# B and C rows loaded in groups of four, B a group ahead of C; sums three slots behind the scans, gates at slots 20 and 6

## What was changed

The rings keep eight buffers, and a load brings four rows in place of two. The order in the queue becomes B of group g, then C of group g-1, across the unit's border too. The identity matmuls follow the scans by three slots in place of four. The gate of the first sixteen states of a half moves from slot 21 to slot 20, that of the second sixteen from slot 5 to slot 6 of the next half. The store of B and C moves from slot 22 to slot 20.

```diff
--- before.py
+++ after.py
@@ -28,19 +28,19 @@
 DVE_TAPS = (4, 5, 6, 7, 8)
 EXP_LN = "natural_log_exp_and_others"
 
-RING, RGRP = 8, 2
+RING, RGRP = 8, 4
 NGRP = RING // RGRP
 DEEP = 8
-LEAD_DRV, LEAD_EXP, LAG = 1, 6, 4
+LEAD_DRV, LEAD_EXP, LAG = 1, 6, 3
 DBANKS, DU_BANK, Y_BANK, W_BANK, V_BANK = 3, 3, 4, 5, 7
 
 F_Z, F_ZC, F_CONV, F_SILU, F_BC, F_BCC, F_DT, F_ABS, F_E, F_LN = 0, 1, 2, 7, 8, 9, 10, 11, 12, 14
 F_X1, F_X2, F_DTS = 13, 17, 19
-B_YZ, B_OUTP, B_YMC, B_YVAR, B_YRSTD, B_YN = LAG + 1, 9, 10, 11, 13, 15
+B_GATE, B_OUTP, B_YMC, B_YVAR, B_YRSTD, B_YN = (20, 6), 9, 10, 11, 13, 15
 B_FC1, B_GELU, B_FC1L, B_FC2, B_XI, B_XK = 18, 20, 21, 24, 26, 29
 U_HAT, U_MEAN, U_SQ, U_VAR, U_RSTD, U_XG, U_XN, U_XN1 = 2, (3, 5), (4, 6), 7, 8, (11, 30), 13, 31
 U_WOUT, U_FIN, U_RES = 29, 31, 3
-S_LOADX, S_STORE, S_SHIFT = 0, 22, (28, 40)
+S_LOADX, S_STORE, S_SHIFT = 0, 20, (28, 40)
 
 
 def exists(u):
@@ -288,19 +288,25 @@
 
             sp.wait_ge(s_c, 1)
 
-            def load_bc(u, g):
+            def load_ring(u, g, w):
+                rep, loaded, used = ((brep, q_bload, q_drv), (crep, q_cload, q_prod))[w]
                 q = g * RGRP
                 j, c, n = q // NQ, q // NS % 2, q % NS
                 r = g % NGRP
-                if q % NQ == 0:
+                if q % NQ == 0 and w == 0:
                     sp.wait_ge(p_bcst, 16 * (2 * u + j + 1))
                     sp.sem_inc(q_turn, 1)
-                for rep, loaded, used, w in ((brep, q_bload, q_drv, 0), (crep, q_cload, q_prod, 1)):
-                    if not (isinstance(u, int) and u == 0 and q < RING):
-                        sp.wait_ge(used, u * (2 * NQ) + (q - RING + RGRP))
-                    sp.dma_start(rep[:, r * RGRP:(r + 1) * RGRP, :].rearrange("p r t -> p (r t)"),
-                                 bcd[j, c, w, n:n + RGRP, :].rearrange("(a r) t -> a (r t)", a=1).to_broadcast(
-                                     [P, RGRP * T])).then_inc(loaded[r], 16)
+                if not (isinstance(u, int) and u == 0 and q < RING):
+                    sp.wait_ge(used, u * (2 * NQ) + (q - RING + RGRP))
+                sp.dma_start(rep[:, r * RGRP:(r + 1) * RGRP, :].rearrange("p r t -> p (r t)"),
+                             bcd[j, c, w, n:n + RGRP, :].rearrange("(a r) t -> a (r t)", a=1).to_broadcast(
+                                 [P, RGRP * T])).then_inc(loaded[r], 16)
+
+            def load_b(u, g):
+                load_ring(u, g, 0)
+
+            def load_c(u, g):
+                load_ring(u, g, 1)
 
             def store_out(b, t, u):
                 sp.wait_ge(u_res, u * 16 + 16)
@@ -345,7 +351,12 @@
 
             def turn(b, t, v):
                 for g in range(whole):
-                    load_bc(v + 1, g)
+                    if g:
+                        load_b(v + 1, g)
+                        load_c(v + 1, g - 1)
+                    else:
+                        load_b(v + 1, 0)
+                        load_c(v, whole - 1)
                     beside(v + 1, g)
                     if g == late:
                         store_out(b, t, v)
@@ -355,7 +366,9 @@
             bc_store(0, 0)
             shift(0, 1)
             for g in range(whole):
-                load_bc(0, g)
+                load_b(0, g)
+                if g:
+                    load_c(0, g - 1)
                 beside(0, g)
             with sp.Fori(0, NB - 1) as b:
                 with sp.Fori(0, UPB) as t:
@@ -363,6 +376,7 @@
             with sp.Fori(0, UPB - 2) as t:
                 turn(NB - 1, t, sp.snap(t + (NB - 1) * UPB))
             turn(NB - 1, UPB - 2, NU - 2)
+            load_c(NU - 1, whole - 1)
             store_out(NB - 1, UPB - 1, NU - 1)
             sp.wait_ge(u_out, 16 * (NU + 1))
 
@@ -1139,9 +1153,9 @@
                             drive_q(u + du, q)
                         if exists(u):
                             scan_q(u, j * NQ + s)
-                        if s == B_YZ and exists(bu):
+                        if s == B_GATE[1] and exists(bu):
                             y_gate(bu, bj, 1)
-                        if s == NS + B_YZ and exists(u):
+                        if s == B_GATE[0] and exists(u):
                             y_gate(u, j, 0)
 
             emit(-1)
```

## The program it belongs to

```python
a = jnp.exp(dt[..., None] * A)                      # DI=128 channels, NS=16 states
bx = dt[..., None] * Bm[:, :, None, :] * xc[..., None]
def step(h, inp):
    a_t, b_t, c_t = inp
    h = a_t * h + b_t
    y = jnp.einsum('bdn,bn->bd', h, c_t)
    return (h, y)
_, ys = lax.scan(step, h0, ...)
y = jnp.swapaxes(ys, 0, 1) + xc * D_par
y = y * jax.nn.silu(z)
return y @ W_outp.T
```

## Where the time went without the edit

| | |
|---|---|
| median of 3 runs | 17490.39 us (17477.02 to 17512.11) |
| profiled execution | 17497.52 us, span 17496.0 us |
| VectorE busy | 16748.0 us, 96% |
| TensorE busy | 15152.8 us, 87% |
| GpSimd busy | 13684.8 us, 78% |
| ScalarE busy | 12367.2 us, 71% |
| hardware DMA queue q1 | 4673.21 MB, 78.7% of 16 engines |
| scans, L1123 | 8192, mean 1271 ns |
| drives, L1114 | 8192, mean 677 ns, 294.1 us idle before them |
| loads of B and C | 8192, 512 KB each |

### Its profile

One profiled execution on the slowest core, in us unless ns is written; L12 is line 12 of the kernel. 1 busy time (PEld: TensorE's weight loads), 2 busy tenths in 40 slices (PEclk: granted clock), 3 DMA queues, 4 the chain that ended last, 5 costly groups with the idle time before them and its releaser, 6 DMA issues.

```text
span 17496.0 us, 198937 instructions
## 1 busy us (share of the span) xinstructions
PE 15152.8 (87%) x33842; PEld 5676.7 (32%) x33842; DVE 16748.0 (96%) x18597; ACT 12367.2 (71%) x16724; POOL 13684.8 (78%) x14673
## 2 busy tenths in 40 slices
PE   1776889999988989889888988899989998999888
PEld 0332333333333333333333333333333333333333
DVE  8887999999999999999999999999999999999999
ACT  0112777777777777777777777777777777777776
POOL 0001888888888888888888888888888888888887
PEclk9898888889888888998988899898898889888898
DMA  4333888888888888888888888888888888888887
GB/s 174 111 116 121 293 291 293 288 295 293 290 292 289 291 288 296 291 294 291 293 291 290 292 291 295 289 293 291 294 291 291 291 290 295 292 292 289 291 293 262
DMA packets 1353751, 4807.98 MB, mean 275 GB/s; under 512 B 157016, under 2 KB 157536, under 8 KB 1337312
## 3 DMA queue, kind: packets, MB, share of 16 engines
q1 hardware_dynamic: 1317856, 4673.21, 78.7%
q0 software_dynamic: 35840, 134.23, 3.0%
HBM read 4571.69 MB, written 167.77 MB: 271 GB/s over the span
## 4 chain that ended last, share of the span: by engine, by line
PE 26%; DVE 22%; issue 20%; POOL 16%; ACT 14%; DMA 1%; DVEq 1%; POOLq 0%; ACTq 0%; SPq 0%
POOL arena L419 13%; DVE arena L1123 12%; PE PS L877 12%; ACT arena L657 5%; DVE arena L1075 4%; PE PS L799 2%; PE PS L772 2%; PE PS L874 2%; DVE PS L1114 2%; ACT xn L559 1%; PE PS L847 1%; POOL rlu L425 1%; PE PS L854 1%; ACT vab L569 1%; PE PS L807 1%
## 5 line engine op out<-in xcount | busy, mean ns | idle before, releaser
L419 POOL TENSOR_TENSOR arena<-arena 128x512 f32<-128x512 f32 x8192 | 10550.8, 1292 | 1045.5 <-DVE arena L1123 996.6
L1123 DVE TENSOR_TENSOR_SCAN arena<-arena,init,PS 128x512 f32<-128x512 f32 x8192 | 10415.7, 1271 | 0.0
L877 PE MATMUL PS<-arena,ident 128*128 128x512 f32 x16384 | 8231.1, 639 | 3.5 <-POOL arena L419 3.2
L657 ACT ACTIVATE arena<-dt,aneg 128x512 f32<-128x512 f32 x8192 | 5457.4, 713 | 590.9 <-DVE arena L1123 568.5
L1114 DVE TENSOR_TENSOR PS<-arena,PS 128x512 f32<-128x512 f32 x8192 | 5547.0, 677 | 294.1 <-DMA arena<-bc_scratch 177.4
L877 PEld LDWEIGHTS PS<-arena,ident 128*128 128x128 f32 x16384 | 3216.7, 204 | 4877.0 <-issue 3771.0
L413 POOL TENSOR_TENSOR init<-arena,keepc 128x2 f32<-128x2 f32 x4096 | 777.8, 190 | 943.4 <-DVE arena L1123 941.9
L840 PE MATMUL PS<-yn,wfc 64*128 64x512 f32 x1536 | 759.2, 853 | 677.2 <-POOL yn L448 677.2
L393 POOL DMA_DIRECT2D x_scratch<-arena x64 | 48.4, 756 | 1587.5 <-DVEq L1079 1536.5
L753 PE MATMUL PS<-arena,dgw 128*128 128x512 f32 x2048 | 941.4, 620 | 322.4 <-DVE dgw L1061 177.7
L799 PE MATMUL PS<-xn,wconv 128*128 128x512 f32 x2048 | 990.1, 606 | 123.2 <-ACT vab L569 123.2
(11 more groups left out here) (159 smaller groups left out, 14419.4 us busy)
## 6 DMA issues: line engine op xcount, KB each, us to landing
arena<-bc_scratch SPq DMA_DIRECT2D x8192, 512.0 KB, 5.5
xn<-xn SPq DMA_DIRECT2D x512, 128.5 KB, 4.5
arena<-in_x SPq DMA_DIRECT2D x64, 1024.0 KB, 4.7
x_scratch<-arena POOLq DMA_DIRECT2D x64, 1024.0 KB, 4.6
xl<-x_scratch SPq DMA_DIRECT2D x128, 512.0 KB, 7.3
fin<-x_scratch POOLq DMA_DIRECT2D x128, 512.0 KB, 9.8
out_y<-fin SPq DMA_DIRECT2D x128, 512.0 KB, 6.1
arena<-in_x SPq DMA_DIRECT2D x48, 1152.0 KB, 5.0
```

The source lines that it names most:

```text
L419: pool.tensor_tensor(prod[:, r, :], hst[:, r, :], crep[:, q % RING, :], ALU.mult).then_inc(q_prod, 1)
L657: act.activation(decay[:, q % DEEP, :], dt[:, j, c * T:(c + 1) * T], ACT.Exp, scale=aneg[:, n:n + 1]).then_inc(q_exp, 1)
L877: pe.matmul(PS[:, Y_BANK, :], ident[:, :], prod[:, q % DEEP, :], start=False, stop=(n == NS - 1), skip_group_check=True).then_inc(q_sum, 1)
L1123: dve.tensor_tensor_scan(hst[:, q % DEEP, :], decay[:, q % DEEP, :], PS[:, drive_bank(q), :], init[:, q:q + 1], ALU.mult, ALU.add).then_in ...
```

## Expected

VectorE was taken to bound the recurrent stage, idle only 49.3 of 2,000 us, so only waits could be won. Sum: 17,490 - 126 (gate) - 110 (loads) + 40 (price) = 17,294 us; range 17,190 to 17,500 us in 8 of 10 cases.

## On the chip

Change in run time: +3.8%.

The changed kernel takes 18159.14 us (median of 4 runs, 18139.08 to 18207.26) against 17500.94 us before (median of 4): 1.0382 times the time, 95% interval 1.0357 to 1.0407, or 658 us more.

What follows compares the result with a forecast made beforehand.

Steps and rivals of the forecast that it cites:

- The gate's 126 us: VectorE's gate waits, 16.0 us in the window: sums a slot earlier and gate a slot later take all 126 us off.
- The B loads' wait: VectorE's load waits, 154 us: B issued first, once in four slots, takes off about 110 us.
- B of four rows lands in time: DMA queue: 1 MB B load issued 8.2 us before first use, estimated to land in 7 us, little to spare.
- C lands behind B and GpSimd starts each group some 1.6 slots late: GpSimd's products: C comes after B, each group starts about 1.6 slots late; the eight product buffers allow six.
- TensorE may wait two slots at the new gate: TensorE at the moved gate: a two-slot wait, some tenth of its time free; 40 us added for the prices together.
- No other new cost: Whole sum: only waits can be won and the change must not make new ones; 40 us is the only addition.
- The strongest way to the other side: Groups of four late beside x, shift and output transfers: four 1 us waits per unit, 17,766 us; slower by over 0.2%: 0.19.

## Review

### Why the prediction was wrong

The forecast was 17,294 us, in a range of 17,190 to 17,500 us; measured were 18,159 us against 17,501 us before. **The main cause of the loss is the order of the first sum and its gate.** With the sums three slots behind the scans, the first sum of each half stands in slot 5, and the gate of the half before, which frees its PSUM bank, in slot 6. TensorE works in program order, so it stood still (5.3 us in one unit read, 68.8 us in 2,000 us where it had been 7.6), and with it the norm's mean, ScalarE's decays and GpSimd's products. Holding the first sums back to slot 7 and changing nothing else took the kernel from 18,159 to 17,762 us, 392 of the 658 us over before; with the old loads the same hold took 636 us off. In the changed kernel it took the idle time before the scans from 372.6 to 46.9 us.

The 266 us that the held kernel still loses stand in VectorE's product dt*x, which waits for the SBUF port behind late GpSimd products: 507 us more than before, against what was won at the drives and gates. The costs are not additive: with the new loads, putting all slots back took only 181 of the 658 us off, since the gates then waited 786.3 us for late sums.

Point by point:

- *The gate's 126 us are won.* Only 23 us were (idle before the gates 122.9 us to 100.3). The last sum did come with more room, but products were late, for the reasons below.
- *The B loads' wait is nearly won, about 110 us.* Right, and more: all 175 us of idle before the drives beyond the dt*x dependency went (294.1 to 119.0). That C waits for late products and holds up the next B was the mechanism: with the slots changed and the loads left alone, that wait grew from 177.4 to 564.4 us.
- *B of four rows lands in time, an estimated 7 us.* B landed in 4.6 us (median), and no drive waited for it. The C load issued behind it took 6.6 us; the median of both is 5.0.
- *C lands behind B and GpSimd starts each group some 1.6 slots late, which the product buffers allow.* The lateness was sized well: the product of state 4 ended 3.8 us behind its scan where it had been 1.4, so 2.4 us or 1.4 slots later. What it touches was missed. The buffers are not the first limit; the gate and the port come before them. GpSimd waited 852 us in the trace for C rows, where it had not waited for them before. With the new loads alone the kernel lost 477 us, 663 us more of idle at the gates against 175 us won at the drives.
- *TensorE may wait two slots at the new gate, but has some tenth of its time free; with the rest, add 40 us.* **This step failed.** The wait itself was seen (two slots, 3.5 us; the profile has 3.8 us a unit, up to 5.3), but was set against an average of idle time. What matters is what stands behind the waiting instruction in the queue. ScalarE's wait for the mean went up to 11.3 us and the scans, which had never waited, waited 373 us. In place of a part of 40 us, the kernel with the first sums held behind the gate puts the price at 392 us.
- *No other new cost.* A second step that is missing from the sum: VectorE's dt*x reads two operands from SBUF, and when GpSimd has a backlog at that moment it waits through one or more of its products. That grew from 136 to 588 us. With one operand in PSUM instead, the changed kernel fell by 447 us against its old distance from before, and the kernel before by 167 us; the difference, 280 us, is the part of the loss that goes through the port. It cannot be added to the 392 us above: both act on the same backlog, and with the sums held the dt*x stall was still 643 us.
- *The strongest way to the other side: groups of four come too late beside the x, shift and output transfers, 17,766 us.* The sign came true, and the measured time lies 393 us above it. No wait of VectorE for a B load was left; the groups that came late were those of C, for GpSimd. Their load stands in the queue behind a B load, on which the queue waited for drives 1309 of 2,000 us; what the other transfers add to it was not tried.

What stays open: with the old loads and the sums held, 448 us of loss remain: 349 us more idle before the drives, 173 us more in dt*x and 34 us before the scans, against 113 us won at the gates. Whether TensorE's burst of five sums or the one slot less of distance makes the products and what hangs on them late was not separated. Nor was B ahead of C timed apart from the groups of four, so which of the two makes C late is not shown. The store of B and C at slot 20 was not timed alone either: in the changed kernel the queue waited 41.3 of 2,000 us for what it stores, and with the sums held it shows no such wait. And the hold moves the first sums away from their products as well as behind the gate, so a part of its 392 us may be fewer waits of TensorE for products.

With one of the two operands of dt*x in PSUM, none of its 512 records lasted over 0.696 us in the changed kernel. The page SBUF — State Buffer of the Trainium skill, section "Who interferes with whom", says that a VectorE instruction with at most one SBUF input does not contend with GpSimd, outside the modes that use two ports. The run agrees with it. The sign stood in the trace before: one dt*x in each unit took 1.71 us, beside three of 0.68 us, and I passed over it:

```profile
9022.24 0.68 DVE L1100 TENSOR_TENSOR PS<-dt,xc 128x512 f32<-128x512 f32 x1
9052.88 1.71 DVE L1100 TENSOR_TENSOR PS<-dt,xc 128x512 f32<-128x512 f32 x1
```

### What to carry to other kernels

When a fixed program of slots is shifted, check for each engine that the releaser of an instruction does not move to a later slot than the instruction, and list what stands behind it in that queue; free time on average does not pay for a wait in the middle of a chain that feeds the bound engine. Two changes that each look like slack for the other should be timed apart: here loads alone cost 477 us, slots alone 1,083 us, both 658 us. And an engine off the critical path with a backlog is no longer off it where the bound engine needs its SBUF port: look for one line whose durations spread (0.67 to 6.6 us here) while its neighbours do not, and give that instruction an operand in PSUM, if it can have one.

### What the runs showed of the hardware

- VectorE's product with two SBUF operands could wait past several GpSimd instructions in a row. In the changed kernel, of 311 records over 0.8 us 141 saw the end of one GpSimd product or sum, 122 of two, 4 of three, 34 of four and 10 of five, the longest 6.6 us for 0.67 us of work. At every end that it waited past, the next GpSimd instruction began without a gap; but in 207 of the 311 another one also began within 0.15 us of the end at which it got its turn, so a gap was not needed, and what decides the turn is not shown. Such a wait is booked as busy time: VectorE showed 95% in a kernel that had lost 658 us.
- B and C rows in loads of 1 MB moved the same 4,673 MB with 728,032 packets in the hardware queue in place of 1,317,856, and took 68.9% of the DMA engines' time in place of 78.7%, in a span 3.7% longer. The median load of 1 MB landed in 5.0 us, that of 512 KB in 5.5 us. The load that stands second of a pair in the queue landed later than the first: 6.6 against 4.6 us with 1 MB, 5.9 against 5.0 us with 512 KB. The DMA engines had less to do, but GpSimd still came to wait for the rows.
